# Feed-forward of a four-layer kernel: a third bank for the first product, maxima ahead of the taps, the input's rounding moved between engines

**Profile.** The page is one execution under the profiler, slowest core; times in us unless marked ns, Lnnn a source line. Parts: engine busy times, 40 slices in busy tenths (PEclk is TensorE's granted clock), DMA queues, the critical chain, the costliest instruction groups (busy, mean ns, idle before and its releaser), DMA issues. The chain is left out here.

```text
span 1705.2 us, 45969 instructions
## 1 busy us (share of the span) xinstructions
PE 1354.4 (79%) x16964; PEld 984.6 (58%) x16964; DVE 1349.4 (79%) x2765; ACT 1256.0 (74%) x2163; POOL 812.4 (48%) x1011
## 2 busy tenths in 40 slices
PE   1699999846677676766669999999996871999997
PEld 0577777623444343444347776777775760788785
DVE  7799999857777777776658999999993683788885
ACT  1699999867877777786558888888886660566664
POOL 1465565413554544545623434343431176566665
PEclk9999999978988888898879999999997675999999
DMA  9400000090000000000000000000000023233321
GB/s 313 133 4 3 4 4 4 3 289 1 1 1 1 1 1 0 1 1 1 12 8 3 3 3 3 11 23 22 24 10 1 23 93 114 72 94 98 102 77 30
DMA packets 64216, 67.86 MB, mean 40 GB/s; under 512 B 14091, under 2 KB 59663, under 8 KB 64016
## 3 DMA queue, kind: packets, MB, share of 16 engines
q1 hardware_dynamic: 54208, 47.96, 9.5%
q0 software_dynamic: 7440, 17.06, 2.8%
q10 hardware_dynamic: 2368, 0.02, 0.1%
HBM read 35.14 MB, written 32.88 MB: 40 GB/s over the span
## 5 line engine op out<-in xcount | busy, mean ns | idle before, releaser
L781 ACT ACTIVATE a_exp<-a_score_t 128x1024 f32<-128x1024 f32 x256 | 264.0, 1031 | 30.8 <-PE a_score_t L572 30.1
L1237 POOL TENSOR_TENSOR b_hidden<-b_hidden,b_shifted 128x508 f32<-128x508 f32 x64 | 80.8, 1262 | 256.1 <-DVE b_hidden L1050 256.1
L986 PE MATMUL b_peaks<-ident,b_hidden 128*128 128x128 f32 x512 | 90.0, 304 | 118.3 <-DVE b_chunk_peaks L1059 117.8
L846 POOL TENSOR_TENSOR a_split<-ctx,a_split 128x256 f16<-128x256 f32 x64 | 42.9, 670 | 261.8 <-ACT a_split L800 261.8
L1232 POOL TENSOR_TENSOR b_hidden<-b_hidden,b_scales 128x512 f32<-128x512 f32 x128 | 165.5, 1314 | 0.0
L986 PEld LDWEIGHTS b_peaks<-ident,b_hidden 128*128 128x128 f32 x512 | 64.4, 156 | 174.4 <-issue 142.6
L960 PE MATMUL b_hid<-b_x_turned,w1t 128*128 128x512 f16 x512 | 154.8, 432 | 4.7 <-DVE b_hidden L1050 3.3
L703 DVE TENSOR_REDUCE a_neg_max<-a_score 128x8 f16<-128x1024 f32 x128 | 156.0, 1219 | 2.2 <-PE a_score L557 1.5
L700 DVE TENSOR_REDUCE a_maxes<-a_score 128x8 f32<-128x1024 f32 x128 | 155.5, 1214 | 0.5 <-PE a_score L557 0.4
L1427 PE MATMUL e_bank<-e_wt,e_turned 128*128 x1092 | 152.4, 273 | 0.9
L1175 ACT ACTIVATE b_hidden<-b_hid,conv_b,taps 128x512 f32<-128x512 f32 x128 | 98.7, 771 | 68.1 <-PE b_hid L960 67.6
(11 more groups left out here) (253 smaller groups left out, 3906.4 us busy)
## 6 DMA issues: line engine op xcount, KB each, us to landing
e_rows<-blank SPq DMA_DIRECT2D x1, 12012.0 KB, 38.7
e_page<-e_rows SPq DMA_DIRECT2D x91, 132.0 KB, 2.1
x<-in_x SPq DMA_DIRECT2D x3, 2048.0 KB, 18.6
ctx<-in_ctx SPq DMA_DIRECT2D x1, 4096.0 KB, 26.9
a_q_turned<-a_neg_max_t SPq DMA_DIRECT2D x256, 2.0 KB
ctx<-in_ctx SPq DMA_DIRECT2D x1, 3072.0 KB, 16.4
a_exp<-in_L_ffn_w SPq DMA_DIRECT2D x2, 1024.0 KB, 9.7
x<-in_x SPq DMA_DIRECT2D x1, 1536.0 KB, 16.1
```

What stands on the lines that cost most here:

```text
L781: nc.scalar.activation(exp32[:, u % 2, 2 * p:2 * p + 2, :], score_t[:, :].rearrange("p (g n) -> p g n", g=2), ACT.Exp, scale=DH ** -0.5 / ...
L986: last = nc.tensor.transpose(peaks[n % 2][:, k * P:(k + 1) * P], hidden[:, n % RING, k * P:(k + 1) * P], m.ident32[:, :])
```

**Timings so far.**

| what | value |
|---|---|
| median of three runs | 1712.85 us (1698.44 to 1713.17) |
| the profiled execution: own time / span | 1707.29 us / 1705.2 us |
| busy in the span: TensorE, VectorE, ScalarE, GpSimd | 79%, 79%, 74%, 48% |
| busy of 115 us within the feed-forward (575 to 690 us): TensorE | 78.81 us, granted clock 0.88 |
| ... VectorE, ScalarE, GpSimd | 85.43, 87.19, 57.56 us |
| GpSimd, a pass over 128x256 f32 in another layer (L868), mean | 729 ns |
| VectorE, rounding of a group's input (L1091), mean | 1375 ns |
| VectorE, a group's input scales (L1076, 1078, 1080, 1083, 1085, 1087), means | 1209, 835, 158, 179, 900, 150 ns |

**Task.**

```python
def act_quant(x):
    scale = 127.0 / jnp.clip(jnp.max(jnp.abs(x), axis=-1, keepdims=True), 1e-05)
    return jnp.clip(jnp.round(x * scale), -128, 127) / scale
...
h = bit_linear(x, w1)                      # act_quant(x) times ternary weights, 256 -> 1024
h = depthwise_conv1d(h.transpose(0, 2, 1), conv_w, conv_b)   # three taps along the tokens
h = h.transpose(0, 2, 1)
h = jax.nn.silu(h)
return bit_linear(h, w2)                   # act_quant(h), 1024 -> 256
...
x = x + jnp.tanh(g_ffn[0]) * _L0_ffn_ref(_layernorm(x, axis=-1), ...)
```

**Modification.** The first product gets a third bank in place of the one that held a constant, and is issued one slot ahead of the chunk's taps; all later lags grow by one, and with them the lead, the ring of hidden chunks and the slots. VectorE takes the maxima and the token scales ahead of a slot's taps, and TensorE puts the second product last in a slot. ScalarE's scaling of the input adds the rounding constant in the same pass; GpSimd subtracts it and scales back, one sequence a slot over four slots. VectorE's rounding pass and ScalarE's pass that scaled back are gone. The constant 1/127 becomes an immediate.

```diff
@@ -58,8 +58,8 @@
 MAGIC = 12582912.0
 OFFSET = 1152.0
 ROUND = 8388608.0 + 0x6400 + OFFSET - 1024.0
-LEAD = 12
-RING = 20
+LEAD = 13
+RING = 21
 SHIFTED = (1, 3, 5, 7)
 
 
@@ -888,7 +888,7 @@
             return ctx.enter_context(nc.psum_tensor(f"b_{name}", [P, 2048 // (4 if dt == F32 else 2)], dt))
 
         x_ps = bank("turn0")
-        hid, level = [bank("hid0"), bank("hid1")], bank("level")
+        hid = [bank("hid0"), bank("hid1"), bank("hid2")]
         out = [bank("out0"), bank("out1")]
         peaks = [bank("peaks0"), bank("peaks1")]
         w1t, w2t, taps, conv_b, in_back, out_back = m.w1t, m.w2t, m.taps, m.conv_b, m.in_back, m.out_back
@@ -954,10 +954,10 @@
                     if c == 0:
                         reach(pe, lo_ok, 2 * t + 2)
 
-                    reach(pe, tap_r, n - 1)
+                    reach(pe, tap_r, n - 2)
                     for d in range(DC):
                         for part in range(2):
-                            last = nc.tensor.matmul(hid[c % 2][:, :], w1t[:, d, c * P:(c + 1) * P],
+                            last = nc.tensor.matmul(hid[n % 3][:, :], w1t[:, d, c * P:(c + 1) * P],
                                                     x_turned[:, t % 2, d, part, :, :].rearrange("p t k -> p (t k)"),
                                                     start=(d == 0 and part == 0), stop=(d == DC - 1 and part == 1))
                     last.then_inc(hid_ok, 1)
@@ -989,7 +989,7 @@
                 def turn_input(t, d):
 
                     if d == 0:
-                        reach(pe, xs_ok, t + 1)
+                        reach(pe, xs_ok, GT * (t + 1))
                         reach(pe, scales_ok, t - 2)
                     reach(pe, lo_ok, 2 * t + d)
                     for k in range(GT):
@@ -1005,40 +1005,39 @@
                     last.then_inc(spread_ok, 1)
 
                 for s in range(slots):
-                    n = chunk_at(s, 0)
+                    n = chunk_at(s, -1)
                     if n is not None:
                         first_product(n)
-                    n = chunk_at(s, 3)
+                    n = chunk_at(s, 4)
                     if n is not None:
                         turn_hidden(n)
-                    for q in range(HC // 2):
-                        t = group_at(s, 17 + 2 * q)
-                        if t is not None:
-                            second_product(t, q)
-                    t = group_at(s, 12)
+                    t = group_at(s, 13)
                     if t is not None:
                         spread_scales(t)
                     for d in range(DC):
                         t = group_at(s, d - 6)
                         if t is not None:
                             turn_input(t, d)
+                    for q in range(HC // 2):
+                        t = group_at(s, 18 + 2 * q)
+                        if t is not None:
+                            second_product(t, q)
 
             @block.vector
             def _(dve):
-                nc.vector.memset(level[:, 0:1], 1.0 / 127.0).then_inc(level_ok, 1)
                 nc.vector.memset(ones16[:], 1.0).then_inc(level_ok, 1)
                 nc.vector.memset(offset[:], -OFFSET).then_inc(level_ok, 1)
 
                 deviation_chain(nc, dve, m, deviation, -0.5)
                 nc.vector.memset(peak_mid[:], 0.0).then_inc(level_ok, 1)
-                dve.wait_ge(level_ok, 4)
+                dve.wait_ge(level_ok, 3)
                 dve.wait_ge(sums_made, 1)
                 nc.vector.tensor_copy(sums[:], out[0][0:1, None, 0:D].broadcast_to([1, 2, D])).then_inc(sums_ok, 1)
 
                 def convolve(n):
 
                     c = n % HC
-                    src = hid[c % 2][:, :].rearrange("p (t k) -> p t k", k=P)
+                    src = hid[n % 3][:, :].rearrange("p (t k) -> p t k", k=P)
                     dst = hidden[:, n % RING, :].rearrange("p (t k) -> p t k", k=P)
                     if c in SHIFTED:
                         reach(dve, shift_ok, shifts(n + 1))
@@ -1066,8 +1065,7 @@
                     reach(dve, back_ok, t)
                     nc.vector.tensor_reduce(peak_mid[:], chunk_peaks[:].rearrange("p c t -> p t c"), AX.X, ALU.max).then_inc(mid_ok, 1)
                     reach(dve, mid_ok, t * MID + 1)
-                    nc.vector.scalar_tensor_tensor(out=peak_mid[:], in0=peak_mid[:], scalar=1e-5, in1=level[:, 0:1].broadcast_to([P, GT]),
-                                                   op0=ALU.max, op1=ALU.mult).then_inc(mid_ok, 1)
+                    nc.vector.tensor_scalar(peak_mid[:], peak_mid[:], 1e-5, 1.0 / 127.0, ALU.max, ALU.mult).then_inc(mid_ok, 1)
                     reach(dve, mid_ok, t * MID + 2)
                     nc.vector.reciprocal(scale_mid[:], peak_mid[:]).then_inc(mid_ok, 1)
 
@@ -1077,18 +1075,13 @@
                     reach(dve, in_ok, t * IN + 1)
                     nc.vector.tensor_tensor(peak_in[:], peak_in[:], m.rstd[:, t, :], ALU.mult).then_inc(in_ok, 1)
                     reach(dve, in_ok, t * IN + 2)
-                    nc.vector.scalar_tensor_tensor(out=peak_in[:], in0=peak_in[:], scalar=1e-5, in1=level[:, 0:1].broadcast_to([P, GT]),
-                                                   op0=ALU.max, op1=ALU.mult).then_inc(in_ok, 1)
+                    nc.vector.tensor_scalar(peak_in[:], peak_in[:], 1e-5, 1.0 / 127.0, ALU.max, ALU.mult).then_inc(in_ok, 1)
                     reach(dve, in_ok, t * IN + 3)
                     nc.vector.reciprocal(scale_in[:], peak_in[:]).then_inc(in_ok, 1)
-                    reach(dve, xs_ok, t)
+                    reach(dve, xs_ok, GT * t)
                     nc.vector.tensor_tensor(back_in[:], peak_in[:], in_back[:, 0:1].broadcast_to([P, GT]), ALU.mult)
                     reach(dve, in_ok, t * IN + 4)
                     nc.vector.tensor_tensor(scale_in[:], scale_in[:], m.rstd[:, t, :], ALU.mult).then_inc(in_ok, 1)
-
-                def round_input(t):
-                    reach(dve, scaled_ok, t + 1)
-                    nc.vector.tensor_scalar(centred[:], centred[:], MAGIC, MAGIC, ALU.add, ALU.subtract).then_inc(xint_ok, 1)
 
                 def low_input(t, d):
                     reach(dve, hi_ok, 2 * t + d + 1)
@@ -1110,29 +1103,26 @@
                         nc.vector.bn_stats(m.stats[:, t * GT + k, :], m.x[:, t * GT + k, :])
 
                 for s in range(slots):
+                    n = chunk_at(s, 5)
+                    if n is not None:
+                        largest(n)
+                    t = group_at(s, 12)
+                    if t is not None:
+                        token_scales(t)
                     n = chunk_at(s, 0)
                     if n is not None:
                         convolve(n)
-                    n = chunk_at(s, 4)
-                    if n is not None:
-                        largest(n)
-                    t = group_at(s, 11)
-                    if t is not None:
-                        token_scales(t)
-                    t = group_at(s, -11)
+                    t = group_at(s, -12)
                     if t is not None:
                         input_scales(t)
-                    t = group_at(s, -9)
-                    if t is not None:
-                        round_input(t)
                     for d in range(DC):
                         t = group_at(s, d - 6)
                         if t is not None:
                             low_input(t, d)
-                    t = group_at(s, 24)
+                    t = group_at(s, 25)
                     if t is not None:
                         finish(t)
-                    t = group_at(s, 26)
+                    t = group_at(s, 27)
                     if t is not None:
                         take_stats(t)
 
@@ -1149,17 +1139,11 @@
                     if t == 0:
                         nc.scalar.preload_act_table(ACT.Silu)
 
-                def scale_input(t):
+                def round_input(t):
                     reach(act, in_ok, t * IN + IN)
                     for k in range(GT):
-                        last = nc.scalar.activation(centred[:, k, :], centred[:, k, :], ACT.Copy, scale=scale_in[:, k:k + 1])
-                    last.then_inc(scaled_ok, 1)
-
-                def unscale_input(t):
-                    reach(act, xint_ok, t + 1)
-                    for k in range(GT):
-                        last = nc.scalar.activation(centred[:, k, :], centred[:, k, :], ACT.Copy, scale=back_in[:, k:k + 1])
-                    last.then_inc(xs_ok, 1)
+                        nc.scalar.activation(centred[:, k, :], centred[:, k, :], ACT.Copy, scale=scale_in[:, k:k + 1],
+                                             bias=MAGIC).then_inc(xint_ok, 1)
 
                 def high_input(t, d):
                     reach(act, x_turn, 2 * t + d + 1)
@@ -1172,11 +1156,11 @@
                     c = n % HC
                     reach(act, hid_ok, n + 1)
                     reach(act, quarter_ok, (n - RING) // 2 + 1)
```

(37 more changed lines are left out.)

**Outcome.** Change in run time: +1.1%.

The changed kernel took 1725.5 us (1723.62 to 1726.03) beside 1708.39 us of the kernel before (1698.44 to 1713.17 over its runs): ratio 1.0106, 95% interval 1.0053 to 1.0158. It is slower, by 1.1%; 1663 us was forecast.

What follows compares the result with a forecast made beforehand. It took a ring through GpSimd's left tap and scaling as the bound: 21.6 us a group plus about 4, so 25.6, 3.3 less, times 16 is 53 us, less 3 for filling; from 1712.85 to about 1663 us, between 1630 and 1697.

Steps and rivals of the forecast that it cites:

- the open ring: Feed-forward: first product, centre tap, taps, maxima, turn, next first product; claimed opened by third bank and new order.
- the 53 us forecast: Feed-forward: 3.3 us less a group, times 16 groups, from 28.9 to about 25.6 us a group.
- GpSimd's passes: Scaling back of the feed-forward's input: four 128x256 passes a group at 0.73 us, 2.9 us, GpSimd 17.4 in all.
- The way to the other side: GpSimd's passes cost 2 us or more, delaying left taps and scaling: 30 us a group, 1730 us; slower by over 1% 0.03.
- The second ring: Feed-forward, centre tap through GpSimd's left tap and scaling, rounding, to next centre tap: 5.4 us a slot pair, 21.6 a group.
- the 25.6 us a group: Feed-forward's forecast pace: 21.6 us through GpSimd's left tap and scaling plus about 4 us not hidden by it.
- extras: About 4 us a group: ScalarE's copies of the turned input and of the scales, and its wait for input scales.
- The wait for the input scales: ScalarE waits in the feed-forward for input scales, made by VectorE one slot earlier in 3.4 us; within about 4 us.
- The extra slot: One slot more to fill in the feed-forward, claimed to cost 3 us.

Runs made afterwards that it cites:

- the kernel at 1641.9 us: The changed kernel with a second buffer for the centred input, and centring, input scales, rounding and scaling back two slots earlier: 1641.9 us, ratio 0.9608 to the kernel before.

**Why the prediction was wrong.**

**The main cause.** The change made the kernel slower because it put the last scaling-back pass of a group one slot ahead of the turn of the input, last in GpSimd's in-order slot, behind a left tap (1.27 us) and a scaling (1.27 us), in the group looked at within a stretch of 10.8 us in which GpSimd had no gap. TensorE, also in order, stood still for it 4.0 us a group, 64.3 us in all 16, with second and first products behind it. With the same passes made two a slot instead of one, so that the last came two slots earlier, and nothing else changed, TensorE waited for them once, for the first group, and the kernel took 1676.14 us instead of 1725.5. That lies within the range of 1630 to 1697 us that was forecast.

**The gain of the open ring: right in kind.** The prediction said that the third bank, the product a slot ahead and the maxima ahead of the taps would free ScalarE from the first product and TensorE from the maxima. ScalarE's wait went from 36.7 us in 230 to 0.0, TensorE's for the maxima from 60.0 to 22.1. With only these parts of the change, the kernel took 1680.25 us beside 1709.04 before, 29 us less. How much of the 53 us forecast these parts should bring, and how much the passes taken off ScalarE and VectorE, the prediction doesn't say; the moved passes alone brought nothing (1708.17 us).

**GpSimd's passes: the step that failed.** The prediction counted them as load, "at its 0.73 us for such a pass 2.9 us, 17.4 in all", and saw that GpSimd stays below the pace. It put their place in GpSimd's queue at nothing, without a reason: it never asked when the last pass comes due, and which engine waits for it. That was to be had from the diff: rounding at lag -11, passes at -10 to -7, turn at -6 (a lag is the number of slots after the group's first), with the input ready for all four passes as early as slot -11. The price was wrong too: a pass took 1.146 us, since the 0.73 us was another operation; 4.6 us a group instead of 2.9. The size isn't what mattered: two kernels with all 64 passes at 1.14 us took 1676.14 and 1641.9 us.

**The way to the other side: the right direction by another mechanism.** The prediction gave 1730 us for passes of 2 us or more, which would fill GpSimd to 23 us a group and delay the left taps and the scaling, and 0.03 for any slowdown beyond 1%. That 1725.5 us lies near is luck: a pass took 1.146 us, and GpSimd was busy 17.6 us of a group of 29.8. ScalarE's wait for the scaling did double over the feed-forward, from 29.9 to 57.1 us. But it was 72.5 us in the kernel at 1641.9 us, and 63.6 us with banks and order alone, where GpSimd makes no such pass at all: it is a wait that shows once the others are open, and doesn't explain a slower kernel.

**The second ring and the 25.6 us a group: not reached by the changed kernel, near in others.** The prediction added a ring from the centre tap through GpSimd's left tap and scaling, 21.6 us a group, and 4 us of extras. The changed kernel was at 29.8. With a second input buffer and the input's passes two slots earlier, the first products span 388.0 us, 24.4 us a group, and ScalarE's and VectorE's largest waits are those of the ring through GpSimd; with two passes a slot it was 26.5, with banks and order alone 27.0. No run measured the 21.6 and the 4 us apart. The 21.6 took 1.27 us for the first scaling; in that timeline it took 1.72, and ended at 564.64 and not near 564.2.

**The wait for the input scales: right.** The prediction counted it among its extras, as VectorE makes them a slot earlier: 0.7 us a group in a stretch of 230 us before, 2.7 after. Its 3.4 us for making them was too much, 2.0 us in the timeline of the changed kernel. It remains in the kernel with two passes a slot, 21.5 us in 230.

**The extra slot: 3 us forecast, not measured by itself.** The changed kernel is 2.5 us longer before the first product and 2.3 behind the last. The kernel with the moved rounding alone, whose hidden chunks keep the old lags, is 2.9 and 3.9 us longer there, that with banks and order alone 0.0 and 3.9. And the sum started from 1712.85 us, where the kernel before took 1708.39 over four runs.

**The parts don't add.** Banks and order alone gave -29 us, the moved rounding alone -1 us, both together +17 us. The kernel with the moved rounding alone has the same late passes, and in the 230 us TensorE waits 1.4 us a group for them. That the slower ring of two banks hides the rest of it is my reading of the waits; no run varied it.

**The single input buffer** cost 14 us of the changed kernel's time, which don't add to the 49 us of the late pass, since with two passes a slot the wait for this buffer fell too, from 22.5 to 3.7 us in 230: the changed kernel centres the next input a slot earlier, in the slot of the second turn of the last one. With a second buffer and all lags kept, it took 1711.27 us. How far the 84 us of the fastest kernel split between the second buffer, the earlier passes and the new places of the centring and the scales wasn't separated further.

**TensorE's pace.** A turn of 128x128 took 421 ns at the median in the changed kernel and 273 with two passes a slot; the granted clock in 460 to 690 us was 0.83, 0.87 before, 0.89 with two passes a slot. In the timeline of the changed kernel TensorE stood idle 3.99 us, and in the 3.69 us behind that the granted clock was 0.50, its level of 1.2 GHz: the four turns took 1.12 us there, and 0.60 in the stretch from 586.29 to 590 us, where it was 1.00. But with two passes a slot there are stretches at 0.50 too (584 to 588 us), and the clock doesn't order the kernels: 0.85 at 1680.25 us with banks and order alone, 0.94 at 1708.17 us with the moved rounding alone. How much of the 49 us it is can't be told from these runs.

**What to carry to other kernels.**

When a step moves to an engine with room, check its due time before its load: list the slot in which its input is ready, the slot in which its reader comes, and what stands ahead of it in the new engine's queue; a reader that is itself in order passes the lateness on to everything behind it. The mean busy share doesn't tell it: GpSimd was 59% busy in the steady stretch and yet, in the group looked at, had no gap in the 9.6 us before its reader came free. Here the last pass was in time three slots ahead of the reader, with 0.7 us to spare in one group, and late one slot ahead; two slots were not tried. Where the buffer's life fills the whole period, a second one can pay, 14 us here. A change of several parts is costed by the waits that each part creates, for in this case a part that gained 29 us alone and one that cost nothing alone lost 17 together.

**What the runs showed of the hardware that wasn't expected.**

A pass of GpSimd with one tensor and two scalars (subtract a constant, multiply by a value of each partition) over 128x256 f32 took 1.146 us at the median, more than its sum of two tensors of that size in another layer, 0.729 us. The Trainium skill, GPSIMD Engine Reference, section Engine selection, calls elementwise operations of GpSimd with one input "roughly line-rate" and those with two about twice as slow as VectorE's. For this pass, which has one input and two operations, the trace disagrees: it is the slower of the two.

VectorE and GpSimd held each other up here. VectorE's rounding of 128x1024 took 1376 ns at the median in the kernel before and 684 ns in the kernel with banks and order alone, the same instruction. In the timeline of the kernel before, it starts while GpSimd adds, and GpSimd's next operation then takes longer as well:

```profile
561.70 1.26 POOL L1237 TENSOR_TENSOR b_hidden<-b_hidden,b_shifted 128x508 f32<-128x508 f32 x1 [3.93 <-DVE b_hidden L1050]
562.13 1.37 DVE L1091 TENSOR_SCALAR b_centred<-b_centred 128x1024 f32<-128x1024 f32 x1
562.92 1.72 POOL L1232 TENSOR_TENSOR b_hidden<-b_hidden,b_scales 128x512 f32<-128x512 f32 x1
```

With banks and order alone it starts first, and GpSimd's add pays instead, 1.65 us instead of 1.26:

```profile
576.17 0.68 DVE L1088 TENSOR_SCALAR b_centred<-b_centred 128x1024 f32<-128x1024 f32 x1
576.33 1.65 POOL L1234 TENSOR_TENSOR b_hidden<-b_hidden,b_shifted 128x508 f32<-128x508 f32 x1 [3.93 <-DVE b_hidden L1049]
```

The Trainium skill, SBUF — State Buffer, section Who interferes with whom, says that a VectorE instruction in a mode with two ports, which a tensor_scalar can enter, contends with GpSimd for a shared pair, and that the one issued first has it for the whole instruction; both timelines agree. The same section has a VectorE instruction with two inputs in SBUF contend with a GpSimd one that reads SBUF. The tiny product of two tensors of four values a partition (the input's largest values by one over the deviation) agrees: 834 ns at the median before, where it met GpSimd's scaling, and 162 ns on average in the changed kernel, where GpSimd stood idle in the timeline. A step of that chain with one input, on four values a partition as well, took 1194 ns on average with banks and order alone, where it started just behind GpSimd's scaling, and 170 ns at the median in the changed kernel:

```profile
569.92 2.48 POOL L1229 TENSOR_TENSOR b_hidden<-b_hidden,b_scales 128x512 f32<-128x512 f32 x2
570.02 1.20 DVE L1078 TENSOR_SCALAR b_peak_in<-b_peak_in 128x4 f32<-128x4 f32 x1
```
